# A graph layer with 16 relations: applying the relation matrices after the sum over edges instead of before it

## What was changed

Layer 0 no longer has the table of transformed rows. The first stage norms the nodes in seven batches and stores one row per node. Each destination and relation of a window of 8 nodes has a key (8 x 16 = 128 keys). In the second stage each tile of gathered rows is multiplied with a one-hot of 128 keys, alone in its half of a bank, and added by VectorE at an offset that is read from SBUF, into a ring of three blocks of 128 nodes x 16 relations. When a block's keys are complete, 32 matmuls apply the relation matrices to it, in two halves between the slots of the next step; ScalarE then clears the block. The placement passes stand alone in the first stage, and the scatters of the last five are the ones put off. The load of the expert weights moves behind layer 0, and the feed-forward result is stored beside the base rows in HBM (the array is twice as wide) rather than kept in the accumulator.

```diff
-    table0 = nc.dram_tensor("table0", (NPAD * RELS, D), F32, kind="Internal").ap()
+    table0 = nc.dram_tensor("table0", (NPAD, D), F32, kind="Internal").ap()
-    base_d = nc.dram_tensor("base_d", (NPAD, D), F32, kind="Internal").ap()
+    base_d = nc.dram_tensor("base_d", (NPAD, 2, D), F32, kind="Internal").ap()
...
+LATE = 5
+SOON = BLOCKS - LATE
...
         # tensor engine, first stage
-            def table_and_ranks(b, q):
-                pe.wait_ge(a_hT, b + 1)
-                for c in range(T_CHUNKS):
-                    pe.wait_ge((a_ev_v, a_ev_s)[c % 2], 4 * b + c // 2 + 1)
-                    for k in range(KD):
-                        ins = pe.matmul(t_banks[c % 4][:, :], hT[:, q, k * P:(k + 1) * P],
-                                        wrel_sb[:, k, c * CH:(c + 1) * CH], start=(k == 0), stop=(k == KD - 1))
...
+            def rank_pass(i, q, n):
+                for k in range(NSPLIT):
+                    rank_split(i, k)
...
         # tensor engine, second stage
-            def sum_window(s, done):
-                for k in range(KD):
-                    for t in range(TG):
-                        ins = pe.matmul(ps_seg[s][:, k * WIN:(k + 1) * WIN], ring[:, s, t, k * P:(k + 1) * P],
-                                        onehot[:, s, t, :], start=(t == 0), stop=(t == TG - 1))
+            def sum_units(i, s):
+                pe.wait_ge(l0["rows"][s], 16 * TG * (i + 1))
+                pe.wait_ge(l0["oh"][s], i + 1)
+                for u in range(UNITS):
+                    n = UNITS * s + u
+                    if n >= SLOTS:
+                        pe.wait_ge(l0["add"], PASS_TILES * i + added_by(n - SLOTS))
+                    else:
+                        wait(pe, l0["add"], PASS_TILES * i - PASS_TILES + added_by(SLOTS * UNITS + n - SLOTS))
+                    for t in range(2 * u, min(2 * u + 2, TG)):
+                        for k in range(KD):
+                            at_ = ((t % 2) * KD + k) * KEYS
+                            ins = pe.matmul(ps_seg[n % SLOTS][:, at_:at_ + KEYS], ring[:, s, t, k * P:(k + 1) * P],
+                                            onehot[s][t], start=True, stop=True)
+                    ins.then_inc(l0["sum"], 1)
+            def transform(b, r, part):
+                slot = r % RBLOCKS
+                half = RELS // 2
+                for rel in range(half * part, half * (part + 1)):
                     for k in range(KD):
+                        keys = acc[:, k, slot * BLOCK_KEYS:(slot + 1) * BLOCK_KEYS].rearrange(
+                            "p (n r) -> p r n", r=RELS)[:, rel, :]
+                        ins = pe.matmul(ps_x[:, 0:D], keys, wrel_sb[:, k, rel * D:(rel + 1) * D],
+                                        start=(rel == 0 and k == 0), stop=(rel == RELS - 1 and k == KD - 1))
+                if part == 1:
+                    ins.then_inc(d0["trans"], 1)
+            def step0(i, r, folds):
+                sum_units(i, 0)
+                if not isinstance(i, int) or i >= 2:
+                    ffn0(i - 2)
+                started = not isinstance(i, int) or i >= 1
+                if started:
+                    pe.wait_ge(l0["add"], PASS_TILES * i + TG)
...
+                    transform(i - 1, r - 1, 0)
+                sum_units(i, 1)
+                if started:
+                    transform(i - 1, r - 1, 1)
+                sum_units(i, 2)
...
         # vector engine, second stage
+            def slot_columns(i, s):
+                dve.load(at_regs, ring_at[0:1, bass.ds(PASS_TILES * i + TG * s, TG)])
+                return [dve.snap(r, min_val=0, max_val=RING_KEYS - RELS) for r in at_regs]
+            def add_units(i, s, columns, units):
+                for u in units:
+                    dve.wait_ge(l0["sum"], SLOTS * UNITS * i + UNITS * s + u + 1)
+                    bank = ps_seg[(UNITS * s + u) % SLOTS]
+                    for t in range(2 * u, min(2 * u + 2, TG)):
+                        wait(dve, l0["add"], PASS_TILES * i + TG * s + t)
+                        cols = acc[:, :, bass.ds(columns[t], KEYS)]
+                        dve.tensor_tensor(cols, cols, bank[:, (t % 2) * KD * KEYS:(t % 2 + 1) * KD * KEYS]
+                                          .rearrange("p (k w) -> p k w", k=KD), ALU.add).then_inc(l0["add"], 1)
+            def step0(i, r, folds):
...
+                columns = slot_columns(i, 0)
+                if routed:
+                    dve.wait_ge(l0["zero"], i - 1)
+                add_units(i, 0, columns, range(UNITS))
+                if started and r % RBLOCKS == 0:
+                    fold_ring_end(i, folds)
+                if more:
+                    make_idx(i + 1, 0)
+                    make_onehots(i + 1, 0)
+                if routed:
+                    node_route(i - 2)
+                columns = slot_columns(i, 1)
+                add_units(i, 1, columns, range(UNITS))
+                if more:
+                    make_idx(i + 1, 1)
+                    make_onehots(i + 1, 1)
+                if routed:
+                    node_ffn(i - 2)
+                if started:
+                    node_sum(i - 1)
+                columns = slot_columns(i, 2)
+                add_units(i, 2, columns, range(SLOTS))
+                if started:
+                    norm_apply(d0, i - 1, z[:, 0:D], h[:, :])
+                add_units(i, 2, columns, range(SLOTS, UNITS))
+                if started:
+                    node_base(i - 1)
+                if more:
+                    make_idx(i + 1, 2)
+                    make_onehots(i + 1, 2)
```

More of the change, by code:

```diff
@@ L194, in gnn_kernel @@
         late_place, late_rec = [], []
-        for k in range(len(LATE_PAIRS)):
+        for k in range(LATE):
             c0 = k * PASS_TILES * (1 + REC)
@@ L273, in gnn_kernel @@
         ps_count, ps_place, ps_tot = ps_y2[0], ps_h[1], ps_y2[1]
-        t_banks = [ps_seg[0], ps_seg[1], ps_seg[2], ps_h[0]]
+        ps_x = ps_y2[1]
+        key_banks = [ps_seg[0], ps_seg[1], ps_seg[2], ps_h[0]]
+        KEY_CHUNKS = [(c * CH, min(CH, LANE_TILES - c * CH)) for c in range(-(-LANE_TILES // CH))]
+        assert len(KEY_CHUNKS) <= len(key_banks)
         s_w = sem("s_wrel_in")
@@ L317, in gnn_kernel @@
         d0 = {n: sem(f"d0_{n}") for n in
-              ("accs", "trA", "x_in", "x1", "bs", "mv", "std", "rstd", "h", "base", "out", "trH", "hT", "rt",
+              ("trans", "x_in", "x1", "bs", "mv", "std", "rstd", "h", "base", "out", "trH", "hT", "rt",
                "w", "wts", "hid", "gelu", "y", "y1", "yw")}
@@ L337, in hold, with passes, both_ways0 @@
             eng.nop(nofuse=True)
[L339 to L351, removed]
-            with eng.If(early):
[L355 to L361, removed]
-            with eng.Else():
[L363 to L366, removed]
+        def passes(eng, one):
+            for i in range(2, BATCHES + 2):
+                one(i, i % 2, i // 2)
+            with eng.Fori((BATCHES + 1) // 2, (SOON - 1) // 2) as j:
+                one(2 * j + 1, 1, j)
+                one(2 * j + 2, 0, j + 1)
+            for i in range((SOON - 1) // 2 * 2 + 1, BLOCKS):
+                one(i, i % 2, i // 2)
+        def both_ways0(eng, early, step, last, general):
+            with eng.If(early):
+                for i in range(RBLOCKS + 1):
+                    step(i, i, i // RBLOCKS)
+                with eng.Fori(1, BLOCKS // RBLOCKS - 1) as j:
+                    for r in range(1, RBLOCKS + 1):
+                        step(RBLOCKS * j + r, r, j + r // RBLOCKS)
+                for i in range(BLOCKS - RBLOCKS, BLOCKS):
+                    step(i, i, i // RBLOCKS)
+                last()
+            with eng.Else():
+                for b in range(RBLOCKS):
+                    general(b, b)
+                with eng.Fori(1, BLOCKS // RBLOCKS) as j:
+                    for r in range(RBLOCKS):
+                        general(RBLOCKS * j + r, r)
+                general(BLOCKS - 1, BLOCKS - 1)
         def both_ways1(eng, early, step):
@@ L430, in _ @@
             sp.dma_start(windows_d, window_made).then_inc(c_wout, 16)
[L431 to L457, removed]
-                    sp.wait_ge(l0["gacc"], g * WINDOWS + 1)
-                    load_edges(g, 0)
+            for t in range(BATCHES):
+                if t + 2 < BATCHES:
+                    load_x(t + 2)
+                sp.wait_ge(n_h, MB * (t + 1))
+                sp.dma_start(batch(table0, t), nbuf[t % 2]).then_inc(n_out[t % 2], 16)
             def block0(b):
@@ L641, in _ @@
+            pool.wait_ge(n_out[0], 16 * ((BATCHES + 1) // 2))
+            pool.wait_ge(n_out[1], 16 * (BATCHES // 2))
+            both_ways0(pool, early_flag0(pool), step0, lambda: None, general0)
             pool.wait_ge(c_rec, 4 * BLOCKS)
-            for k in range(len(LATE_PAIRS)):
+            for k in range(LATE):
                 for t in range(PASS_TILES):
@@ new lines, in _, with pass_and_norm @@
+            place_pass(0, 0, 0)
```

(143 more changed lines are left out.)

591 lines of the change are left out of this document (241 added, 350 removed).

## What the kernel has to compute

```python
def _L0_gnn_ref(h, weight, norm, src, dst, rel_type):      # weight: 16 x 256 x 256
    transformed = jnp.einsum('ni,rio->rno', h, weight)
    msg = transformed[rel_type, src] * norm
    return jax.ops.segment_sum(msg, dst, num_segments=h.shape[0])

def _spmm(edge_row, edge_col, edge_val, x, n_nodes):
    return jax.ops.segment_sum(edge_val[:, None] * x[edge_col], edge_row, num_segments=n_nodes)

def reference(...):
    x = x + _L0_gnn_ref(_layernorm(x), L0_gnn_weight, edge_weight1, src, dst, edge_type_16)
    x = x + _L0_ffn_ref(_layernorm(x))   # top half by router weight: gelu(x w1 + b1) w2 + b2, times that weight
    x = x + _L1_gnn_ref(_layernorm(x), src, dst, edge_weight)   # _spmm(src, dst, ...), two 256 x 256 products
    x = x + _L1_ffn_ref(_layernorm(x))   # 8 experts, the top 2 of each node
    return x
```

## Where the time went without the edit

| what | value |
|---|---|
| time, median of 3 runs (lowest to highest) | 6686.46 us (6684.19 to 6690.69) |
| the profiled execution's span | 6695.6 us |
| share of the span: PE, DVE, ACT, POOL | 76%, 51%, 16%, 72% |
| the chain that ended last | POOL 48%, PE 34%, issue 16%, DVE 1%, DMA 1% |
| one step of the second stage, from one y1 addition (L1009) to the next | 3001.09 to 3042.27 us |
| an addition of 256 columns on DVE, one operand in PSUM (L994, L1009) | 425 ns |
| a norm's route through ACT (idle of DVE before L979), 42 times | 71.4 us in total |
| the first stage's L1484 (512 columns), all records | 647.9 us in three banks |

### Its profile

The page is one execution under the profiler, slowest core; times in us unless marked ns, Lnnn a source line. Parts: engine busy times, 40 slices in busy tenths (PEclk is TensorE's granted clock), DMA queues, the critical chain, the costliest instruction groups (busy, mean ns, idle before and its releaser), DMA issues.

```text
span 6695.6 us, 105708 instructions
## 1 busy us (share of the span) xinstructions
PE 5080.8 (76%) x31670; PEld 4266.4 (64%) x31670; DVE 3394.5 (51%) x10988; ACT 1046.1 (16%) x2751; POOL 4808.5 (72%) x4981
## 2 busy tenths in 40 slices
PE   5565565665626777777777774399999999999999
PEld 3222232222316777677777773389999999999998
DVE  8566565665642333333333334556666666666663
ACT  0000000000000111111111111012222222222223
POOL 2777777777777777777777777777777777777760
PEclk9788787888865777777777776589999999999999
DMA  2111111111123333333333332433333333333361
GB/s 111 59 55 67 55 55 55 68 55 67 55 91 103 112 112 112 113 112 112 113 112 112 112 112 55 143 113 114 114 114 109 108 109 108 109 108 109 108 96 16
DMA packets 397405, 629.55 MB, mean 94 GB/s; under 512 B 218474, under 2 KB 280946, under 8 KB 390676
## 3 DMA queue, kind: packets, MB, share of 16 engines
q0 software_dynamic: 212304, 441.24, 24.0%
q10 hardware_dynamic: 21168, 115.61, 4.3%
q1 hardware_dynamic: 163860, 71.89, 4.1%
HBM read 494.70 MB, written 133.65 MB: 94 GB/s over the span
## 4 chain that ended last, share of the span: by engine, by line
POOL 48%; PE 34%; issue 16%; DVE 1%; DMA 1%; POOLq 0%; DVEq 0%; ACT 0%; ACTq 0%; SPq 0%
POOL ring L610 22%; POOL records L588 21%; PE ps_seg L1616 11%; PE ps_y L1603 10%; PE ps_h L1594 10%; POOL records L644 2%; POOL ring L655 1%; PE ps_seg L1571 1%; PE ps_t L1635 0%; DVE onehot L710 0%; PE ps_t L1420 0%; DMA out_x<-w_sb 0%; PE ps_t L1580 0%; PE ps_seg L1511 0%; DMA records<-rec_out,place_i 0%
## 5 line engine op out<-in xcount | busy, mean ns | idle before, releaser
L610 POOL DMA_INDIRECT ring<-table,idx x1617 | 1538.7, 952 | 493.0 <-issue 490.5
L655 POOL DMA_INDIRECT ring<-table,rec_in x1536 | 1470.6, 957 | 539.2 <-issue 467.6
L588 POOL DMA_INDIRECT records<-rec_out,place_i x1452 | 1449.0, 998 | 546.3 <-issue 440.3
L1511 PE MATMUL ps_seg<-onehot,ring 128*128 128x64 f32 x6468 | 965.2, 325 | 267.2 <-DMA ring<-table,idx 267.2
L1511 PEld LDWEIGHTS ps_seg<-onehot,ring 128*128 128x128 f32 x6468 | 957.5, 240 | 277.9 <-DMA ring<-table,idx 275.4
L1616 PE MATMUL ps_seg<-onehot,ring 128*128 128x64 f32 x6144 | 772.2, 281 | 140.6 <-DMA ring<-table,rec_in 139.2
L1616 PEld LDWEIGHTS ps_seg<-onehot,ring 128*128 128x128 f32 x6144 | 757.5, 200 | 148.5 <-DMA ring<-table,rec_in 145.0
L1257 DVE TENSOR_TENSOR acc<-acc,ps_seg 128x128 f32 x1728 | 497.9, 288 | 637.7 <-PE ps_seg L1616 351.3
L1594 PEld LDWEIGHTS ps_h<-hT,arena 128*128 128x128 f32 x6272 | 760.1, 192 | 19.4 <-issue 1.7
L1594 PE MATMUL ps_h<-hT,arena 128*128 128x128 f32 x6272 | 768.1, 276 | 0.7 <-issue 0.7
L1603 PE MATMUL ps_y<-arena,hid 128*128 128x256 f32 x3136 | 765.3, 387 | 4.3 <-DVE w_sb L1230 4.3
(11 more groups left out here) (229 smaller groups left out, 5644.7 us busy)
## 6 DMA issues: line engine op xcount, KB each, us to landing
table<-arena ACTq DMA_DIRECT2D x49, 2048.0 KB, 6.6
ring<-table,idx POOLq DMA_INDIRECT x1617, 2.7
ring<-table,rec_in POOLq DMA_INDIRECT x1536
records<-rec_out,place_i POOLq DMA_INDIRECT x1452
arena<-in_ew SPq DMA_DIRECT2D x2, 4096.0 KB, 20.5
rec_in<-records SPq DMA_DIRECT2D x441, 6.0 KB, 1.8
xa<-in_x SPq DMA_DIRECT2D x49, 128.0 KB
xb<-in_x SPq DMA_DIRECT2D x49, 128.0 KB, 2.1
```

Source lines behind the costliest of these rows:

```text
L588: pool.indirect_dma_start(records, bass.IndirectOffsetOnAxis(ap=place_i[:, q, t:t + 1], axis=0), rec_out[:, q, t, :], None).then_inc(c_out ...
L610: pool.indirect_dma_start(ring[:, s, t, :], None, table0, bass.IndirectOffsetOnAxis(ap=idx[:, s, t:t + 1], axis=0)).then_inc(l0["rows"][s] ...
L655: pool.indirect_dma_start(bring[s][:, t, :], None, table1, bass.IndirectOffsetOnAxis(ap=rec_in[:, s, t, 0:1], axis=0)).then_inc(b_rows[s], 16)
L1511: ins = pe.matmul(ps_seg[s][:, k * WIN:(k + 1) * WIN], ring[:, s, t, k * P:(k + 1) * P], onehot[:, s, t, :], start=(t == 0), stop=(t == TG ...
```

## Timing with the edit

The edit cost 5.8% of the run time.

The changed kernel takes 7073.15 us (7067.59 to 7077.2, 4 runs), the kernel before in the same session 6687.68 us. The ratio is 1.0577 with a 95% interval of 1.0562 to 1.0592: slower by 385 us, where 712 us were forecast (7400 us, range 7050 to 7720 us).

What follows compares the result with a forecast made beforehand. The prediction took GpSimd's one-at-a-time indirect transfers as the bound: steps growing from 41.4 to 54 us, times 49, cost 617 us, plus about 50 for placement passes and 50 for base array and tail, giving 7400 us, range 7050 to 7720.

Steps and rivals of the forecast that it cites:

- The first stage has nothing to give back: First stage: removed relation matrices and 16 rows per node lie beside GpSimd's chain of 1,452 scatters, so nothing is gained.
- TensorE's work fills the step: Second stage: key products 16.6 us, relation products 15.6, feed-forward about 9; 41 us a step, all that the gathers leave.
- The order within a step: Second stage: TensorE and VectorE hand over in turns, 52 us a step laid out, 54 with some work at lower clock.
- matrix work at the lower clock: Second stage: some of TensorE's matrix work runs at the lower clock, making the laid-out step of 52 us 54 us.
- A relation product of 256 columns: Second stage, TensorE: 0.49 us each at full clock; 32 products with the relation matrices take 15.6 us a step.
- the 20 us: Step's order: slot 0 ends 7 us in; slot 2 with the norm runs from 39 to 48, its one-hots to 52.
- the eleven offsets: Second stage: VectorE reads eleven offsets per slot; named without a time.
- the additions: Second stage: VectorE makes 33 additions of 256 columns a step, about 0.47 us each, where it had 3.
- Slot 2 with the norm: Step's order in the second stage: follows the second half of the relation products, from 39 to 48 us.
- The two terms outside the steps: Added to the steps' 617 us: about 50 us for placement passes, 50 us for the base array and last blocks' tail.
- the passes that now stand together: End of the first stage: five unscattered placement passes stand together and add about 50 us.
- the doubled base array and the last blocks: Outside the steps: the doubled read of the base array and the last blocks' tail add 50 us.

## Afterwards

### Why the direction was right and the size was not

**The main cause.** The change makes VectorE load eleven column offsets into registers for every slot of 11 tiles. With the registers loaded once ahead of the stage instead (the true columns are left out), and nothing else in the order of work changed, the kernel took 6805.81 us instead of 7073.15: 267 us, about 70% of the 385 us that the change cost. The load took 2.5 us in the median of 147 (1.3 to 3.2 us). Ahead of slot 2's additions VectorE stood still for 3.44 us with it and for 0.38 us without it. With freshly loaded registers a register instruction also stands ahead of each addition, so that they follow each other by 0.54 us instead of 0.45. TensorE, whose three banks hold two tiles each, stands still meanwhile, and behind such waits its granted clock fell to 0.50, which made the rest of the slot take 4.1 us instead of 2.9. Over the stage the granted clock was 0.92 with the loads and 0.96 without them.

The runs take load and register instructions away together. An estimate from the two traces divides the gain: 3.1 us a step for the idle time ahead of slot 2, and 22 times 0.09, or 2.0 us, for the additions of slots 2 and 0, together 5.1 of the 5.4 us by which the step got shorter (48.1 to 42.8). Addressing by register itself costs nothing, since constant columns gave 6733.29 us and registers loaded once 6736.1 us, both with slot 2's one-hots moved.

The Trainium skill, "Perfetto Trace Analysis", section Sequencer Loop, says that a sequencer pushes engine instructions into a queue and carries out control instructions itself. The trace agrees: the load leaves 0.28 us of idle time when eleven one-hots (3.0 us) are queued ahead of it and 2.73 us when none are.

**The rest.** Moving slot 2's one-hots behind slot 0's additions, with the registers loaded once, took another 70 us and brought the step to 41.5 us, the gathers' own pace. 44 us over the kernel before remain (6736.1 against 6691.74). In the profile of that kernel the first gather starts 36 us later than before. The trace of the changed kernel shows why: the last five placement passes of VectorE, 26.4 us each, whose scatters are put off, run until 2047 us, while the scatters end at 2001 us, and GpSimd waits 48.9 us for its first indices. No run took these passes away.

**The first stage has nothing to give back: right.** The scatters took 1897 us instead of 1910, though the products with 16 matrices and the writing of 16 rows per node were gone.

**TensorE's work fills the step: right.** 41 us were forecast. Measured are 48.1 us less 6.7 us of waits for additions. This is why every hold-up counts: the work before was about 30 us in a step of 41.4, with 11 us to spare. With half of the relation products left out the changed kernel took 6826.99 us, 246 us less, nearly as much as without the loads. The two gains can't be added up: work and hold-ups stand in one loop, whose floor is the 41.4 us of the gathers.

**The order within a step: right in its shape, too long in its terms.** It was laid out as 10 us for the feed-forward part, 8 for half of the relation products, 6 for slot 1, 8 for the other half and 20 for slots 2 and 0, and 2 more for matrix work at the lower clock: 54 us. The trace has 9.1, 7.1, 5.1, 7.2 and 19.5 us, together 47.9, with the lower clock in the last term. A relation product of 256 columns was priced at 0.49 us from layer 1 and took 0.457 us; the feed-forward part and slot 1 had each been given about 1 us too much. The lower clock came as forecast, in this step only behind the two waits: 4.12 and 4.04 us instead of 2.92, some 2.3 us by that comparison, though the mean of the stage rose from 0.70 to 0.92. 54 us forecast against 48.1 measured, times 49, are 289 of the 327 us by which the forecast was too high.

**What was missed inside the 20 us.** The forecast named the eleven offsets and gave them no price, and gave the additions 0.47 us, where they followed each other by 0.54. Halving the additions took only 125 us off; taking the loads away took 267. Slot 2 with the norm had been given 9 us and took 11.6 (3062.88 to 3074.43 us in the trace), with the 3.44 us of standing still in it. The sum came out close because its other terms had room: slot 2's one-hots 3.1 us instead of 4, slot 0 4.8 us instead of 7.

**Where luck comes in.** 7073.15 us lies just above the lower end of the forecast's range, 7050 us. Without the loads, which had no price in it, the same order of work took 6805.81 us, well below that end. That is a loss of 114 us from everything that the forecast did price, where it had 712; an unpriced term brought the kernel into the range.

**The two terms outside the steps.** 50 us for the passes that now stand together: the first gather came 32.7 us later. 50 us for the doubled base array and the last blocks: the stretch from the last gather to layer 1 grew by 15.4 us, as the late scatters, 214 us long, cover most of it.

### What to carry to other kernels

When work moves from an idle engine's stage into a stage whose other engines have just enough slack, count the hand-overs, not only the busy time: here a VectorE that was 54% busy stopped a TensorE that was 84% busy. Loads of registers from memory are work of the engine's instruction stream. They show as "issue" idle time of the next instruction, and by name only in the rows of the sequencer; put them where the engine would wait anyway, ahead of the wait and behind queued work, and price them before choosing data-dependent columns. A taken-away load and a moved block of one-hots told the cause; the group with the most busy time, the additions, was not it.

### What the runs showed of the hardware beyond the forecast

A load of eleven registers on VectorE took 2.5 us in the median, as long as five or six additions of 256 columns (eleven take 4.97 us in the kernel with registers loaded once). Where the loop over three steps goes back to its start, 2.7 to 3.4 us passed between VectorE's branch and the sequencer's next instruction, in the changed kernel and in every variant of it. Queued one-hots cover most of that; with slot 2's one-hots moved away, branch and load together left VectorE idle for up to 6.3 us.

The granted clock of the changed kernel's first stage reads 1.00 throughout, but its bf16 matmuls of 490 columns took 608 ns, against a median of 370 ns in the kernel before. The line of the changed kernel and then that of the kernel before (ns min/median/max):

```profile
L1450 PE MATMUL ps_h<-onehot,before_bf x343: 447/608/612, 76.6 to 2042.5; 128*128 128x490 bf16 x148, 128*128 128x294 bf16 x24
```

```profile
L1471 PE MATMUL ps_h<-onehot,before_bf x343: 287/370/612, 83.5 to 1911.2; 128*128 128x490 bf16 x148, 128*128 128x294 bf16 x24
```

The smallest time is that of 294 columns. Between 294 and 490 columns lie 161 ns in the changed kernel, 0.82 ns a column, and 83 ns before, 0.42 ns a column: the 1.2 and the 2.4 GHz level. So by their durations the matmuls of the changed kernel's first stage ran at the lower level, with no fall in the records; between passes TensorE had been idle for some 20 us. Only the placement passes that end behind the last scatter can have made the kernel longer by it, which no run measured. The Trainium skill, "TensorE: Matmul & The Clock Gate", section Seeing it yourself, warns that the clock's trace events have been seen to be unreliable on trn2; this trace agrees for the first stage, where durations of one shape are the safer reading. In the second stage records and durations tell the same.
